# The fp8 weight rounding of an FFN cut into pieces and spread over two stages, with O computed ahead of W

## What was changed

The four passes are split into helpers (exponent bits, rounding constant, rounding). Both weights get value and constant tiles of their own (4 x 2048 values per partition). In the first attention, the passes of w_fc up to the constant stay ahead of the statistics of O; its rounding follows the product W * Y, and then w_proj is scaled. The rest of w_proj's passes stand in the FFN, behind the rounding of the FFN's input and ahead of the loop over H, and a new semaphore holds the projection until they are done. TensorE issues O before W.

```diff
+def exponent_of(nc, steps, v, magic):
     steps.mark(nc.vector.tensor_scalar(magic.bitcast(U32), v.bitcast(U32), EXP_BITS, None, ALU.bitwise_and))
     steps.settle()
+def grid_of(nc, steps, magic):
     steps.mark(nc.vector.tensor_scalar(magic, magic, FP8_MIN_NORMAL, FP8_GRID, ALU.max, ALU.mult))
     steps.settle()
+def round_to(nc, steps, v, magic, out):
+    steps.mark(nc.vector.tensor_tensor(v, v, magic, ALU.add))
+    steps.settle()
+    return nc.vector.tensor_tensor(out, v, magic, ALU.subtract)
...
 # class Fp8
+        self.WFCV = T.view(30720, 2048)
+        self.WPROJV = T.view(32768, 2048)
+        self.WFCM = T.view(34816, 2048)
+        self.WPROJM = T.view(36864, 2048)
...
 # first attention, TensorE
             spread_max(nc, pe, T, F, 1, 0, 2, 2, 3, amax_ready, amax_turned, scale_ready, scale_spread)
-            pe.wait_ge(q_ready, 4)
-            pe.wait_ge(wg_in, 16)
-            for b in range(B):
 ...
             for h in range(L0_H):
 ...
+            pe.wait_ge(q_ready, 4)
+            pe.wait_ge(wg_in, 16)
+            for b in range(B):
 ...
             pe.wait_ge(w_ready, 4)
...
 # first attention, VectorE
-            weights_to_grid(T.wfc[:, :, :].rearrange("p c n -> p (c n)"), 0, F.WFC8[:, :, :].rearrange("p c n -> p (c n)"))
+            steps.mark(nc.vector.tensor_scalar(F.WFCV[:, :], T.wfc[:, :, :].rearrange("p c n -> p (c n)"), F.inv[:, 0:1], None, ALU.mult))
+            steps.settle()
+            exponent_of(nc, steps, F.WFCV[:, :], F.WFCM[:, :])
+            grid_of(nc, steps, F.WFCM[:, :])
             dve.wait_ge(o_mm, 4)
             row_stats(nc, steps, T, lambda b: O_banks[:, :, b, :], GN_EPS, var_ready)
...
                 nc.vector.tensor_tensor(Y[:, b, :], Y[:, b, :], W[:, b, :], ALU.mult).then_inc(wy_ready, 1)
-            weights_to_grid(T.wproj[:, :, :].rearrange("p f d -> p (f d)"), 1, F.WPROJ8[:, :, :].rearrange("p f d -> p (f d)"))
+            steps.mark(round_to(nc, steps, F.WFCV[:, :], F.WFCM[:, :], F.WFC8[:, :, :].rearrange("p c n -> p (c n)")))
+            steps.mark(nc.vector.tensor_scalar(F.WPROJV[:, :], T.wproj[:, :, :].rearrange("p f d -> p (f d)"), F.inv[:, 1:2], None, ALU.mult))
+            steps.settle()
...
 # FFN, TensorE
             pe.wait_ge(r_ready, 2 * L0_FC)
+            pe.wait_ge(wproj_ready, 1)
             for f in range(L0_FC):
...
 # FFN, VectorE
             nc.vector.tensor_tensor(F.deq[:, 0:1], F.scale[:, 0:1], F.scale[:, 2:3], ALU.mult).then_inc(dequant_ready, 1)
+            exponent_of(nc, steps, F.WPROJV[:, :], F.WPROJM[:, :])
+            grid_of(nc, steps, F.WPROJM[:, :])
+            round_to(nc, steps, F.WPROJV[:, :], F.WPROJM[:, :], F.WPROJ8[:, :, :].rearrange("p f d -> p (f d)")).then_inc(wproj_ready, 1)
             for f in range(L0_FC):
```

More of the change, by code:

```diff
@@ L107, with to_fp8_grid @@
 FP8_GRID = 1.5 * 2.0 ** 20
-def to_fp8_grid(nc, steps, v, magic, out):
+def exponent_of(nc, steps, v, magic):
     steps.mark(nc.vector.tensor_scalar(magic.bitcast(U32), v.bitcast(U32), EXP_BITS, None, ALU.bitwise_and))
     steps.settle()
+def grid_of(nc, steps, magic):
     steps.mark(nc.vector.tensor_scalar(magic, magic, FP8_MIN_NORMAL, FP8_GRID, ALU.max, ALU.mult))
     steps.settle()
+def round_to(nc, steps, v, magic, out):
+    steps.mark(nc.vector.tensor_tensor(v, v, magic, ALU.add))
+    steps.settle()
+    return nc.vector.tensor_tensor(out, v, magic, ALU.subtract)
+def to_fp8_grid(nc, steps, v, magic, out):
+    exponent_of(nc, steps, v, magic)
+    grid_of(nc, steps, magic)
     steps.mark(nc.vector.tensor_tensor(v, v, magic, ALU.add))
@@ L177, in l0_attention @@
     F = Fp8(T)
-    WV = T.view(20544, 2048)
-    MAGIC = T.view(14336, 2048)
     KT = T.view(0, L0_H * N).rearrange("p (h n) -> p h n", h=L0_H)
@@ L294, in _ @@
             spread_max(nc, pe, T, F, 1, 0, 2, 2, 3, amax_ready, amax_turned, scale_ready, scale_spread)
+            for h in range(L0_H):
+                pe.wait_ge(a_ready, 2)
+                pe.wait_ge(inv_ready, 1)
+                for g in range(2):
+                    nc.tensor.matmul(PS[:, 2 * h + g, :], AT[:, h, :],
+                                     V[:, h, 4 * g:4 * g + 4, :].rearrange("p b e -> p (b e)"),
+                                     start=True, stop=True).then_inc(o_mm, 1)
             pe.wait_ge(q_ready, 4)
@@ L302, in _ @@
                     t.then_inc(w_mm, 1)
[L303 to L309, removed]
             pe.wait_ge(w_ready, 4)
@@ L391, in l0_ffn @@
     inv_ready, v_ready, h8_ready, proj_mm, x_done = map(sem, ("l0f_inv", "l0f_v", "l0f_h8", "l0f_proj_mm", "l0f_x"))
+    wproj_ready = sem("l0f_wproj8")
     X, PS = T.X, T.PS
```

## The computation

```python
def _L0_xattn_ref(x, k, v, Wh, wg_w, wo_w, gn_gamma, gn_beta):
    ...
    A = jnp.maximum(jnp.abs(masked.sum(axis=0)), 1.0)
    O = jnp.einsum('hst,bthe->bshe', A, V).reshape(b, s, dim)
    mu = O.mean(axis=-1, keepdims=True)
    var = O.var(axis=-1, keepdims=True)
    Y = (O - mu) / jnp.sqrt(var + GN_EPS) * gn_gamma + gn_beta
    W = jax.nn.relu(x @ wg_w)
    return W * Y @ wo_w

def _L0_ffn_ref(x, w_fc, w_proj):
    def _fp8_matmul(x2d, w):
        scale_x = jnp.maximum(jnp.max(jnp.abs(x2d)) / FP8_MAX, 1e-06)
        scale_w = jnp.maximum(jnp.max(jnp.abs(w)) / FP8_MAX, 1e-06)
        x8 = (x2d / scale_x).astype(jnp.float8_e4m3fn)
        w8 = (w / scale_w).astype(jnp.float8_e4m3fn)
        return jnp.matmul(x8.astype(x2d.dtype), w8.astype(x2d.dtype).T) * (scale_x * scale_w)
    ...
    h = jnp.square(jax.nn.relu(_fp8_matmul(x2d, w_fc)))
    out = _fp8_matmul(h, w_proj)
```

## Baseline

| | |
|---|---|
| time, median of 3 runs | 1147.07 us |
| the profiled execution's own time | 1141.78 us |
| its span in the profile | 1139.6 us |
| PE busy, share of the span | 824.8 us, 72% |
| DVE busy | 552.7 us, 49% |
| ACT busy | 280.6 us, 25% |
| POOL busy | 125.2 us, 11% |
| first attention ends, FFN's first VectorE work begins | 75.98 us |
| FFN ends, next block's first VectorE work begins | 162.73 us |

### Profiler output for the unedited kernel

How to read it: one execution, slowest core, us unless ns; L and a number is a source line. 1 busy time by engine, 2 the same in 40 slices (tenths; PEclk the granted TensorE clock), 3 DMA queues, 4 the chain that set the end, 5 groups by cost and what they waited for, 6 DMA issues and landing times. The chain is left out here.

```text
span 1139.6 us, 14181 instructions
## 1 busy us (share of the span) xinstructions
PE 824.8 (72%) x5333; PEld 556.7 (49%) x5334; DVE 552.7 (49%) x1166; ACT 280.6 (25%) x446; POOL 125.2 (11%) x107
## 2 busy tenths in 40 slices
PE   4743244179999568696998999999965365588884
PEld 3531122025444356453886666666833244465553
DVE  2887889366776344424422222221278368531223
ACT  2104202014445304463111111111122221112320
POOL 0000013000000103000130000000531000150004
PEclk8966557569999888798899999999988678698997
DMA  8000017332120000002970011101224330622223
GB/s 292 1 0 1 0 47 157 99 111 70 60 81 10 20 22 7 0 2 86 410 288 5 28 37 38 37 28 33 74 69 110 107 89 16 197 84 60 79 69 106
DMA packets 69523, 86.36 MB, mean 76 GB/s; under 512 B 21026, under 2 KB 60946, under 8 KB 67730
## 3 DMA queue, kind: packets, MB, share of 16 engines
q1 hardware_dynamic: 64354, 75.31, 21.4%
q0 software_dynamic: 3072, 8.39, 2.2%
q10 hardware_dynamic: 2032, 1.77, 0.5%
HBM read 60.94 MB, written 20.58 MB: 72 GB/s over the span
## 5 line engine op out<-in xcount | busy, mean ns | idle before, releaser
L1501 PE MATMUL PS<-arena,XN 128*128 x368 | 139.9, 523 | 11.0 <-ACT XN L1573 9.3
L782 DVE TENSOR_REDUCE arena<-PS 128x2 f32<-128x512 f32 x128 | 81.8, 684 | 51.8 <-PE PS L674 50.8
L1453 PE MATMUL PS<-XNT,arena 128*128 128x256 f32 x448 | 105.0, 393 | 0.9 <-ACT CTX L1579 0.9
L1501 PEld LDWEIGHTS PS<-arena,XN 128*128 128x128 f32 x368 | 67.1, 192 | 72.1 <-issue 66.4
L1711 DVE TENSOR_TENSOR CTX<-CTX,PS 128x640 f32<-128x640 f32 (+1 forms) x46 | 26.6, 579 | 152.6 <-ACT CTX L1587 152.6
L745 ACT ACTIVATE arena<-PS 128x1024 f32<-128x1024 f32 x64 | 65.6, 1024 | 122.1 <-PE PS L694 122.1
L1453 PEld LDWEIGHTS PS<-XNT,arena 128*128 128x128 f32 x448 | 88.1, 198 | 14.4 <-ACT CTX L1579 1.8
L674 PE MATMUL PS<-arena 97*128 97x256 bf16 x256 | 49.8, 308 | 46.0 <-DMA arena<-arena 40.8
L1520 PE MATMUL PS<-arena,XN 128*128 x322 | 77.5, 380 | 1.6 <-DVE XN L1715 1.6
L1675 DVE TENSOR_TENSOR arena<-CTX,PS 128x256 f32<-128x256 f32 x56 | 23.6, 421 | 99.8 <-ACT CTX L1567 99.7
L708 PE MATMUL PS<-arena 128*32 128x256 f32 x1024 | 69.6, 391 | 0.0
(11 more groups left out here) (268 smaller groups left out, 1261.5 us busy)
## 6 DMA issues: line engine op xcount, KB each, us to landing
arena<-in_l2f_gate_up SPq DMA_DIRECT2D x10, 1280.0 KB
arena<-in_l2f_down SPq DMA_DIRECT2D x10, 640.0 KB
CTX<-slot_rows SPq DMA_DIRECT2D x46, 128.0 KB, 2.1
arena<-scr_k SPq DMA_DIRECT2D x24, 192.0 KB
arena<-scr_q SPq DMA_DIRECT2D x24, 192.0 KB
arena<-arena SPq DMA_DIRECT2D x1, 3584.0 KB, 23.0
arena<-in_l3f_gate_up SPq DMA_DIRECT2D x10, 352.0 KB
slot_results<-CTX SPq DMA_DIRECT2D x24, 128.0 KB, 1.7
```

The lines of the kernel that those rows point to most:

```text
L782: nc.vector.tensor_reduce(MX[:, b, PC * k:PC * k + PC], PS[:, n % 2, :].rearrange("p (c s) -> p c s", c=PC), AX.X, ALU.max).then_inc(probe ...
L1453: t = nc.tensor.matmul(PS[:, n % 4, half * QUARTER:(half + 1) * QUARTER], WSGU[p // 4][:, c, half * cols + starts[k]:half * cols + starts[ ...
L1501: i = nc.tensor.matmul(GU[:, lo:hi], ROWST[:, t % 2, c, :], WGU[:, bass.ds(expert[t], 1), c, lo:hi], start=(c == 0), stop=(c == DC - 1))
```

## Forecast, written ahead of the run

VectorE and TensorE hand work to each other in the first attention and FFN; VectorE bounds the FFN from the overrun on. Sum -6.35 - 0.2 + 0.6 = -5.95, giving 1141 us, 8 times in 10 between 1135 and 1144.5.

## Measured

The kernel needs nearly the same time, 0.45% less.

| | before | after |
|---|---|---|
| median, 10 runs each | 1144.59 us (1140.61 to 1147.07) | 1138.79 us (1135.52 to 1142.09) |
| ratio of the times, 95% interval | | 0.9955 [0.9936, 0.9973] |
| second comparison: ratio, 8 runs after, 27 before | | 0.9943 [0.9917, 0.9969] |
| first traced execution: span | 1139.6 us | 1138.2 us |
| PE busy / DVE busy in it | 824.8 / 552.7 us | 831.5 / 553.2 us |

What follows compares the result with a forecast made beforehand.

Steps and rivals of the forecast that it cites:

- The main cause: First attention: statistics of O start near 44.7 instead of 51.05 us, 6.35 us earlier.
- W and what follows it are not late, and move up: First attention, TensorE: W ends near 51.7 us, wanted at 54.8; the output product's end moves from 74.05 to about 67.7.
- The rounding left behind W * Y stays hidden: First attention, VectorE: about 5.9 us of passes stay hidden behind 12.35 us of TensorE's transposes and output product.
- The loss in the FFN: FFN, VectorE: the second weight's passes, about 7.15 us, overrun the idle 6.55 us; about 0.6 us lost.
- The step that failed: the clock: Ahead of the transposes: pause shrinks from 10.76 to under 4 us; a better clock there could give 0.2 us.

## Afterwards

### Why the prediction was right

The forecast was a gain of 5.95 us, to 1141 us; the measured gain is 5.8 us by the medians, 1144.59 to 1138.79 us, ratio 0.9955 [0.9936, 0.9973]. A gain of over half a per cent was called likelier than one within it; the ratio puts it at 0.45%, just within, and its interval covers both. The forecast level lies 2.2 us too high because it was subtracted from a median of three runs, 1147.07, where ten gave 1144.59.

Three traces of each kernel were compared over the stretch that the change touches, from the moment when the weights' scales have been read to the end of the FFN. In one trace of the changed kernel and two of the kernel before, W, O and the output product all ran at the full clock; these are called the full-clock traces. Between them the stretch is 5.95 us shorter (122.10 and 116.15 us).

**The main cause.** The statistics of O start earlier, because both things that they waited for were moved: O no longer stands behind W on TensorE, and 4.6 us of rounding no longer stand ahead of the statistics on VectorE. In the full-clock trace they start 4.09 us after the weights' scales are read, against 10.42 before: 6.33 us, forecast 6.35. With O put ahead of W and nothing else the ratio was 0.9994 [0.9974, 1.0014], with the rounding in pieces but O still behind W 1.0006 [0.9988, 1.0025]; neither has a gain by itself that the times show.

**W and what follows it are not late, and move up.** W was to be in time behind O, and the transposes and the output product were to move up with the statistics. In the full-clock trace they did: the FFN starts 28.93 us after the scales instead of 35.35, 6.4 us earlier.

**The rounding left behind W * Y stays hidden.** It was to be covered by the transposes and the output product. It was, but with little to spare at the full clock: there the first of the four additions to X came straight behind VectorE's last pass, and the last two waited 1.04 us each for TensorE. With the second weight's four passes put back there, the additions began 2.8 us after TensorE's product was done, and the kernel took 1143.31 us, ratio 0.9969 [0.9948, 0.999]. By that trace some 1.8 us of the 5.95 would be left at the full clock, an estimate. Moving these passes to the FFN is therefore a needed part of the gain, for without it VectorE and not TensorE ends the attention; the prediction priced only their cost in the FFN.

**The loss in the FFN.** The second weight's passes overrun VectorE's pause by a little: forecast 0.6 us, measured 0.45 (the FFN block takes 87.21 us instead of 86.77, the same in the three traces of each kernel to 0.03 us).

**The step that failed: the clock.** The pause ahead of the transposes was to shrink from 10.76 to under 4 us, and a better clock there was to give 0.2 us more. The pause shrank to 3.85 us, but the clock still fell at its end or just behind it in all three traces of the changed kernel, and the transposes took 4.33 to 4.44 us against 4.44 before. In two of the three the clock was also at 0.50 during part of O and of the output product, which took 5.37 instead of 3.67 and 8.8 to 8.9 instead of 7.14 us; only 2.4 to 2.5 us of gain are left against the two better traces of the kernel before. The third trace had neither loss and shows 5.95 us. The kernel before pays the same way in some executions: its third trace lost 1.7 us in W and 1.8 us in the output product. So both orders can be hit, and the means of three traces differ by 4.8 us. That the medians came out at 5.8 us needs losses of about the same size on both sides. The prediction did not foresee them, three traces of each kernel do not show how often they come, and that they cancel in the medians is not shown: this part of the agreement is luck as far as is known.

With TensorE kept busy by idle products in its pauses, so that the clock stayed at full in both kernels, the stretch is 6.86 us shorter (122.22 and 115.36 us), and the medians are 1143.99 and 1136.36 us. Of this 6.32 us are the earlier statistics. Another 0.88 us come from VectorE: with the transposes at full clock too (3.55 us) the kernel before ends its attention with VectorE's passes, not with TensorE's product, and the change takes these away as well. The FFN gives back 0.34 us.

**What stays open.** How often either kernel meets the lower clock, and at which places, is known from three traces each. Both kernels' times spread over 6 to 12 us from run to run, and the stretch behind the FFN alone, which the change does not touch, took 976.9 to 981.2 us in these traces; what drives that spread was not tried.

### What to carry to other kernels

When a wait ends on two engines at nearly the same time, moving one of them gains at most the distance to the other, here 1.7 us or nothing; move both, and price the pair. Work taken out of a queue has to be put where its engine truly waits and nothing behind it is due: the same four passes cost about 0.45 us in VectorE's pause in the FFN, and delayed the additions behind them at the attention's end, which ended 5.26 us after TensorE's product instead of 0.73 by the traces. A gain of a few microseconds is not read from one pair of traces when TensorE's clock falls at different places in each execution: take several traces, compare them by a mark inside the stretch, and take the size of the gain from the medians of many runs.

### What the runs showed of the hardware

The granted clock fell in the middle of running products: in O near 41.9 and 41.5 us in two traces of the changed kernel, after pauses of 1.67 and 0.54 us of TensorE, and in W of the kernel before near 41.4 us after a single pause of 1.67 us, with W running since 40.19. The same programs with the same pauses kept 1.00 there in other executions. Around the pause of 3.9 us ahead of the transposes, the clock fell near 55.5 us and came back near 65.8, about 3.5 us into the output product, in one execution, 1.76 us lost; in another it fell near 56.2 and was back near 59.6, ahead of that product. With 15 idle products in the pauses the kernel before kept 1.00 from 27 to 73 us, and they cost nothing that can be seen: ratio 0.9977 [0.9956, 0.9998].
